# Copying the first image's keys and queries part by part, the first half of the queries ahead

## What was changed

The first image's copies get a function of their own. In it the keys' lead part is copied as soon as ScalarE has cast it, the middle part when VectorE has made it, the last part after that; then the queries' first half in the same order, then their second half. The completions of keys and first half count on one semaphore, those of the second half on another, and `rep_ready` is raised once for each. VectorE drains and signals after the middle part. TensorE waits for the first count ahead of unit 0 and for the second ahead of unit 16. The copies of all other images are as before.

```diff
+            def first_copies():
+
+                def keys(term, part):
+                    sp.dma_start(krep[0][term * CH:(term + 1) * CH, :, :], parts["k"][:, part, :]).then_inc(rep_dma[0], 16)
+
+                def queries(term, part, th):
+                    sp.dma_start(qrep[0][term * CH:(term + 1) * CH, th, :, :],
+                                 parts["q"][:, part, th * HALF:(th + 1) * HALF]).then_inc(rep_dma[th], 16)
+
+                sp.wait_ge(lead_ready, 1)
+                for term in (0, 3, 5):
+                    keys(term, 0)
+                sp.wait_ge(middle_ready, 1)
+                for term in (1, 4):
+                    keys(term, 1)
+                sp.wait_ge(parts_ready, 1)
+                keys(2, 2)
+                sp.wait_ge(lead_ready, 2)
+                for term in (0, 1, 2):
+                    queries(term, 0, 0)
+                sp.wait_ge(middle_ready, 2)
+                for term in (3, 4):
+                    queries(term, 1, 0)
+                sp.wait_ge(parts_ready, 2)
+                queries(5, 2, 0)
+                for term, part in enumerate((0, 0, 0, 1, 1, 2)):
+                    queries(term, part, 1)
+                for th, copies in enumerate((2 * TERMS, TERMS)):
+                    sp.wait_ge(rep_dma[th], 16 * copies)
+                    sp.sem_inc(rep_dma[th], -16 * copies)
+                    sp.sem_inc(rep_ready, 1)
+                sp.sem_inc(parts_free, 1)
...
-            replicate(0, 0)
+            first_copies()
...
                 dve.wait_ge(kq_full, n + 1)
-                split_parts(nc.vector, own, which)
+                whole, (lead, middle, last) = full[which][:, :], (parts[which][:, p, :] for p in range(3))
+                own.done(nc.vector.tensor_tensor(middle, whole, lead, ALU.subtract))
+                dve.sem_inc(middle_ready, 1)
+                own.done(nc.vector.tensor_tensor(rest[:, :], whole, lead, ALU.subtract))
+                own.done(nc.vector.tensor_tensor(last, rest[:, :], middle, ALU.subtract))
                 dve.sem_inc(parts_ready, 1)
...
                 if c == 1:
                     act.sem_inc(kq_full, 1)
+                    act.sem_inc(lead_ready, 1)
...
             pe.wait_ge(rep_ready, 1)
             for unit in range(2 * LEAD):
+                if unit == MH:
+                    pe.wait_ge(rep_ready, 2)
...
-            pe.sem_inc(rep_ready, -1)
+            pe.sem_inc(rep_ready, -2)
```

More of the change, by code:

```diff
@@ L185, in many_heads @@
         parts_free = sem("parts_free")
+        lead_ready = sem("lead_ready")
+        middle_ready = sem("middle_ready")
         rep_ready = sem("rep_ready")
```

## What the kernel has to compute

```python
def block(x, ...):                     # x: (8, 128, 1024)
    h = group_norm(x) * gamma + beta   # 32 groups
    q, k, v = Wq @ h + bq, Wk @ h + bk, Wv @ h + bv
    # first two blocks: 8 heads of 16 channels each
    w = softmax(einsum('bct,bcs->bts', q * scale, k * scale))
    a = einsum('bts,bcs->bct', w, v)
    return x + Wp @ a + bp
```

## Where the time went without the edit

| | before |
|---|---|
| median of 3 runs | 2148.68 us |
| lowest, highest | 2147.79, 2150.66 us |
| the profiled execution's own time | 2148.4 us |
| its span in the trace | 2146.5 us |
| TensorE (PE) busy | 2068.1 us, 96% |
| VectorE (DVE) busy | 1807.5 us, 84% |
| ScalarE (ACT) busy | 1702.9 us, 79% |
| GpSimd (POOL) busy | 521.7 us, 24% |

### One profiled run, no edit

How to read it: one execution, slowest core, us unless ns; L and a number is a source line. 1 busy time by engine, 2 the same in 40 slices (tenths; PEclk the granted TensorE clock), 3 DMA queues, 4 the chain that set the end, 5 groups by cost and what they waited for, 6 DMA issues and landing times. The chain is left out here.

```text
span 2146.5 us, 61768 instructions
## 1 busy us (share of the span) xinstructions
PE 2068.1 (96%) x25634; PEld 1188.3 (55%) x25634; DVE 1807.5 (84%) x3176; ACT 1702.9 (79%) x3107; POOL 521.7 (24%) x689
## 2 busy tenths in 40 slices
PE   2999999999999999999999999999979999999998
PEld 0354454545545444444544444454548888888887
DVE  2999989989898998989899898989657777777776
ACT  1388788787878878787887878888878888888887
POOL 3113030311303032130312303030023333333331
PEclk9999999999999999999999999999989999999999
DMA  5043242514324152332414234241021121211111
GB/s 74 17 83 58 63 83 54 101 40 83 63 58 87 50 102 44 77 71 52 96 46 95 48 73 75 61 92 41 19 77 51 37 71 35 71 48 59 56 36 52
DMA packets 81755, 134.08 MB, mean 62 GB/s; under 512 B 17632, under 2 KB 50528, under 8 KB 81504
## 3 DMA queue, kind: packets, MB, share of 16 engines
q1 hardware_dynamic: 78240, 129.70, 27.6%
q10 hardware_dynamic: 3264, 0.79, 0.3%
HBM read 53.12 MB, written 17.83 MB: 33 GB/s over the span
## 5 line engine op out<-in xcount | busy, mean ns | idle before, releaser
L462 DVE TENSOR_REDUCE h_half_nmax<-h_s_ps 128x1 f32<-128x512 f32 x2048 | 1279.6, 684 | 129.5 <-PE h_s_ps L698 109.0
L613 ACT ACTIVATE h_probs<-h_st_ps 128x512 f32<-128x512 f32 x2048 | 1094.2, 600 | 263.4 <-PE h_st_ps L698 258.1
L698 PE MATMUL h_s_ps<-h_krep,h_qrep 96*32 96x512 bf16 x8192 | 863.0, 386 | 27.2 <-SPq L247 21.2
L698 PE MATMUL h_st_ps<-h_qrep,h_krep 99*32 99x512 bf16 x8192 | 850.4, 381 | 13.6 <-ACT h_probs L613 12.1
L689 PE MATMUL h_pv<-h_probs,h_vT 128*32 128x512 f32 x4096 | 543.6, 593 | 1.0 <-ACT h_probs L613 0.7
L698 PEld LDWEIGHTS h_s_ps<-h_krep,h_qrep 96*32 96x32 bf16 x8192 | 262.8, 96 | 395.1 <-DVE h_half_nmax L462 172.1
L698 PEld LDWEIGHTS h_st_ps<-h_qrep,h_krep 99*32 99x32 bf16 x8192 | 275.7, 97 | 301.2 <-ACT h_probs L613 116.5
L1354 PE MATMUL o_s<-o_k,o_q 128*128 128x512 f32 x768 | 223.9, 428 | 8.9 <-DVE o_q L1175 5.8
L362 POOL TENSOR_SCALAR h_nparts<-h_nmax 128x16 bf16<-128x16 f32 x64 | 16.3, 254 | 848.6 <-DVE h_nmax L470 848.6
L1354 PE MATMUL o_pv<-o_pT,o_vT 128*128 128x512 f32 x768 | 207.3, 406 | 0.8 <-ACTq L1281 0.8
L1169 DVE TENSOR_TENSOR o_pT<-o_t,o_pT 128x512 fp32r<-128x512 f32 x256 | 164.5, 684 | 44.0 <-ACT o_pT L1306 41.6
(11 more groups left out here) (116 smaller groups left out, 1317.6 us busy)
## 6 DMA issues: line engine op xcount, KB each, us to landing
h_krep<-h_kp SPq DMA_DIRECT2D x96, 256.0 KB, 5.4
h_qrep<-h_qp SPq DMA_DIRECT2D x192, 128.0 KB, 4.0
x_res<-out_dram SPq DMA_DIRECT2D x24, 512.0 KB, 3.7
num<-av SPq DMA_DIRECT2D x128, 64.0 KB
rrep<-rden_dram SPq DMA_DIRECT2D x16, 512.0 KB
out_dram<-o_y SPq DMA_DIRECT2D x16, 512.0 KB
out_dram<-h_y SPq DMA_DIRECT2D x15, 512.0 KB, 2.7
o_x_in<-out_dram SPq DMA_DIRECT2D x15, 512.0 KB, 3.5
```

The lines of the kernel that those rows point to most:

```text
L462: reduce = nc.vector.tensor_reduce(half_nmax[:, c, unit:unit + 1], s_ps[bank(2 * n + c)][:, :], AX.X, ALU.max, negate=True)
L613: nc.scalar.activation(probs[g % 2][:, j, :], st_ps[bank(n)][:, :], ACT.Exp, scale=1.0 / CH ** 0.5).then_inc(exp_done, 1)
L698: product = nc.tensor.matmul(to[columns, :], stationary[:, columns], moving, start=True, stop=True)
```

## Expected

The prediction took the start-up to be bound by the bytes of the copies, with everything later behind it. Its terms summed as 3.7 + 7.2 - 0.2 = 10.7 us, so 2148.7 - 10.7 = 2138.0 us, range 2135.0 to 2142.5.

## On the chip

The edit hardly moved the run time (-0.48%).

| | before | after |
|---|---|---|
| median | 2148.68 us | 2138.55 us (5 runs, 2137.49 to 2139.95) |
| ratio, 95% interval | | 0.9952 (0.9940 to 0.9963) |
| the profiled execution's own time | 2148.4 us | 2137.49 us |
| its span | 2146.5 us | 2135.8 us |
| first row score | 52.63 us | 42.31 us |

The change makes the kernel 10.1 us faster, 0.48%. The timeline of the kernel after, whose lines answer to the earlier trace rows: start, duration, engine, line (the helper of the matmuls is now line 738), operation, and in brackets the idle time before it with what ended it.

What follows compares the result with a forecast made beforehand.

Steps and rivals of the forecast that it cites:

- The stretch is bound by the copies, and what is won there reaches the end: Start-up: copies, bound by bytes, hold back the first row score; TensorE, busy nine tenths or more later, carries 10.7 us through.
- The earlier issue of the keys: Start-up: the keys' copies start at the end of the bf16 cast, 19.3 us instead of 23.06 us, saving 3.7 us.
- The second half of the queries, no longer waited for: Start-up: first scores skip waiting for six copies, 0.79 MB; at 106 to 111 GB/s about 7.2 us saved.
- If the queue serves copies in the order of issue: Start-up copy queue: the condition on which the 7.2 us from the second query half rested.
- the case that the forecast priced at 2145 us: Start-up copy queue: if it mixed the query halves, only the 3.7 us would stay, giving 2145 us.
- The drains on VectorE: Start-up: semaphore operations and one short drain added, about 0.1 us each, off the path; 0.2 us subtracted in the sum.
- The clock: Granted clock's dip: two more slices at 0.8 would cost 21 us, 2159 us; strongest way to slower, slower overall given 0.03.

## Looking back

### Why the prediction was right, and where a size in it was off

The main cause of the gain is that TensorE's first row scores, which nothing can run ahead of, start 10.3 us earlier, at 42.31 us instead of 52.63 us. 6.2 us of this come from no longer waiting for the second half of the queries, which is copied last (its count is raised at 48.4 us, that of the rest at 42.2 us), 3.4 us from issuing the first copy earlier, and 0.7 us from an order of copies that goes through the queue faster. The kernel went from 2148.68 to 2138.55 us; 2138.0 us were forecast.

- **The stretch is bound by the copies, and what is won there reaches the end.** Right. Both traces have TensorE idle until the sync engine signals the copies (21.20 us before, 10.39 us after), then 29.81 us from the first row score to the first score of the loop over the images. The span fell by 10.7 us, the median by 10.1 us.
- **The earlier issue of the keys was put at 3.7 us.** Right in size. From the start of the keys' bf16 cast to the first issue, 4.40 us passed before and 0.75 us pass now, 3.65 us less. The forecast's own difference, 23.06 - 19.28 us, is 3.8 us, and 0.13 us of it go into the wait on the cast. In the trace the issue moved from 23.06 to 19.66 us, 3.4 us, since the cast itself came 0.25 us later in this execution. With the early issue and the new order of copies but all 18 copies still waited for, the kernel took 2143.57 us, 5.4 us less than before, with the first row score 4.6 us earlier; 0.8 us of that belong to the order.
- **The second half of the queries, no longer waited for, was put at 7.2 us.** The mechanism was right, the term was mis-sized: it is 6.2 us (the first row score starts at 42.31 us; with the wait for the later signal it would have been near 48.5 us). The forecast divided 0.79 MB by 106 to 111 GB/s. The 106 came from a window from 47 to 51 us in which the kernel before ran out of copies; from 38 to 50 us its rate was 115 GB/s, which would give 6.8 us. And that rate belonged to the order in which that kernel copied: the kernel after moves its queries at 124 GB/s, which gives 6.3 us. With the copies issued as late as before, but in the new order and with the first half waited for alone, the first row score came 6.7 us earlier than before and the kernel took 2142.82 us, 6.2 us less; that 6.7 us holds this term and the order's 0.7 us.
- **"If the queue serves copies in the order of issue."** It does, nearly. With the second half copied ahead of the first and every count left alone, the first row score went back to 47.99 us and the time to 2143.80 us. So the case that the forecast priced at 2145 us, both halves mixed in the queue, did not arise. The Trainium skill, page "DMA: Bandwidth & Descriptors", section "Queues, rings and completion order", says that on each DMA engine descriptors are consumed in ring order; the traces agree, with 6.1 us between the two orders.
- **A term that the forecast did not have: the order of the query copies, 0.7 us.** The kernel before sent the two halves of a term back to back, both into the same 16 partitions, at a mean of 115 GB/s. The kernel after changes partitions with each query copy and has 124 GB/s. With the late issue and the one wait of before and only this order changed, the time from the first issue to the first row score was 28.44 us, and with the halves in turn but never two copies into the same partitions 28.68 us, against 29.57 us.
- **The drains on VectorE were put at about 0.1 us each, off the path, and yet 0.2 us was taken off the sum.** Each takes about 0.2 us: for the keys, the second subtraction starts 1.38 us after the first (19.60 to 20.98 us) instead of 1.14 us (19.36 to 20.50 us). They are off the path as said, since the queue still had earlier copies to move when the last parts came, so no run shows the 0.2 us on the path.
- **The clock was the way to the slow side.** The dip did not grow: the granted clock is 0.91 over the stretch from 1540 to 1620 us in both traces, though the dip comes about 10 us earlier in the kernel after.

That the total came within 0.6 us is in part luck. Forecast was 3.7 + 7.2 - 0.2 = 10.7 us; found at the first row score was 3.4 + 0.7 + 6.2 = 10.3 us, with a term 1 us too large and a term of 0.7 us left out.

### What to carry to other kernels

In a start-up that nothing overlaps, add up the bytes that the first consumer truly reads, put these ahead in the queue and give them a count of their own. The count alone is worth nothing if the bytes are issued last: with the same counts and the other order, the first row score came at 47.99 us instead of 42.31 us and the kernel took 2143.80 us instead of 2138.55 us. A later wait for the rest is free as long as the work in between, here 16 units of 1.2 us, is longer than the rest takes to land, here 6.2 us. And a rate read from a trace belongs to that trace's order of copies and to its window: keep the window inside the time in which the queue is full, and ask whether the change alters the order before multiplying bytes by it.

### What the runs showed of the hardware

Copies within the core's memory into 16 partitions ran at 97 to 129 GB/s in slices of 1.1 us, from the third slice to the last but one, while the loads over many partitions that follow them reached 350 GB/s in a slice of the same trace. The rate depends on the neighbours in the queue. Where two query copies of 128 KB in a row fill the same 16 partitions the mean was 115 GB/s, and where each goes to other partitions than the one ahead 122 to 124 GB/s. In slices of 0.25 us a copy runs at 94 to 119 GB/s most of the time, with one peak of 139 to 168 GB/s for each change to other partitions. That the next copy begins while the last one drains would explain the peaks; this was not measured apart.

One change of partitions brought no peak. With the keys copied in the order of terms 0, 3, 5, 1, 4, 2, the last of them goes into partitions 32 to 47 and the first query copy into partitions 0 to 15. With the keys in the order 0 to 5, the last goes into partitions 80 to 95. Both lines start at the same point of the copying (0.3 us apart in time) and have the same order of queries, in slices of 0.25 us; first the kernel with the late issue and the first half waited for alone (from 34 us), then the kernel with only the order of the query copies changed (from 34.3 us):

```profile
GB/s 131 90 74 123 123 123 98 106 180 131 90 74 111 102 102 106 102 103 98 119 102 102 156 131 102 107 148 135 115 102 123 160 106 107 119 152 131 102 102 156
```
```profile
GB/s 123 98 74 123 115 123 115 90 188 123 98 66 119 98 98 111 115 156 123 115 102 148 135 111 98 144 148 106 107 127 156 106 107 119 152 131 106 102 156 131
```

The second line has a peak of 156 in slice 18 that the first lacks; from the next peak on, in slice 22 or 23, they run alike. The other three traces with that order of keys lack it too, and the other two without it have it.

The Trainium skill, page "SBUF — State Buffer", section "Door 1: The DMA port swizzle", says that DMA bandwidth depends on how many of 16 ports the partitions reach, and gives 4 ports and about 109 GB/s (104 measured) for partitions 0 to 15. By that page neighbouring groups of 16 partitions lie on different ports, and partitions 0 to 15 and 32 to 47 on the same four. The rates between the peaks here, 94 to 119 GB/s, agree with the first. The missing peak fits the second: a change of partitions that keeps the ports gains nothing. This rests on one change of partitions, seen in four traces, and no run was made to test it.
